# Pairwise interactions of 32 embeddings: first loads on one queue, rows picked in four parts, new orders for each tile, adding DMAs for two stacks

### What does this kernel compute?

```python
e = jnp.stack([tbl_0[ids[:, 0]], tbl_1[ids[:, 1]], ..., tbl_31[ids[:, 31]]], axis=1)   # (512, 32, 64)
p = e[:, ROW_IDX]                                    # (512, 496, 64), all pairs of fields
q = e[:, COL_IDX]
z = jnp.einsum('bne,hne,bnh->bn', p, kernel, q)      # (512, 496); kernel is (64, 496, 64)
h = jnp.concatenate([z, dense_ctx], axis=1)          # (512, 512)
h = jnp.maximum(h @ W_top1 + b_top1, 0.0)            # 512 -> 512
h = jnp.maximum(h @ W_top2 + b_top2, 0.0)            # 512 -> 256
y = h @ W_top3                                       # 256 -> 1
```

### What was edited?

It has four parts. First, the numbers of the rows, the broadcast ids and the small tables are all issued on SyncE's queue, ahead of the pair kernel, and two small loads are merged into one; the tower's weights are issued only when the first tile's gathers have landed. Second, the eight fields of the first tile are picked in four parts of two rows instead of two parts of four; their matmuls write to other PSUM places, and two small VectorE operations take the place of product and reduction. Third, `ORDER`, `REDUCER`, `SHARE`, `HALVED_AFTER`, `TENSOR_STEPS`, `SCALAR_STEPS` and the places of block 2 are new in every tile. Fourth, in tiles 2 and 3 a DMA that adds to its target folds slices 48 to 63 of the first stack onto slices 32 to 47, and TensorE adds up 48 slices instead of 64.

```diff
-HOT_PARTS = 2
+HOT_PARTS = 4
...
 ORDER = [
-    [0, 1, 2, 3, 4, 18, 16, 17, 6, 7, 5, 19, 21, 8, 9, 20,
-     22, 10, 11, 23, 24, 25, 14, 15, 13, 27, 12, 26, 30, 29, 28, 31],
-    [0, 1, 16, 2, 18, 4, 3, 5, 17, 6, 19, 7, 21, 8, 9, 20,
-     22, 10, 11, 24, 25, 23, 15, 14, 12, 13, 27, 29, 30, 31, 26, 28],
-    [0, 1, 16, 2, 18, 4, 3, 5, 17, 6, 19, 7, 21, 8, 9, 20,
-     22, 10, 11, 24, 25, 23, 15, 14, 12, 13, 27, 29, 30, 31, 26, 28],
-    [1, 0, 2, 3, 4, 16, 5, 17, 6, 18, 7, 19, 21, 9, 8, 20,
-     22, 10, 11, 23, 24, 25, 13, 14, 15, 12, 27, 26, 29, 30, 31, 28],
+    [1, 0, 2, 3, 16, 5, 4, 6, 17, 7, 18, 19, 9, 21, 20, 24,
+     11, 10, 8, 27, 13, 23, 30, 12, 15, 14, 22, 31, 26, 29, 25, 28],
+    [4, 17, 5, 2, 1, 0, 16, 19, 7, 3, 18, 6, 21, 20, 9, 8,
+     24, 25, 23, 11, 22, 10, 13, 14, 15, 12, 27, 29, 26, 31, 30, 28],
+    [4, 17, 5, 2, 1, 0, 16, 19, 7, 3, 18, 6, 21, 20, 9, 8,
+     24, 25, 23, 11, 22, 10, 13, 14, 15, 12, 27, 29, 26, 31, 30, 28],
+    [17, 19, 5, 4, 16, 18, 0, 1, 3, 21, 6, 7, 9, 8, 2, 24,
+     20, 22, 10, 23, 12, 14, 11, 15, 13, 25, 30, 31, 27, 29, 26, 28],
 ]
 
 
 BLOCKS = [[0, 1, 3, 4, 16, 17, 6, 18], [10, 22, 11, 23, 12, 13, 14, 15],
-          [2, 5, 7, 19, 8, 20, 9, 21], [24, 25, 26, 27, 28, 29, 30, 31]]
+          [2, 7, 21, 5, 8, 19, 9, 20], [24, 25, 26, 27, 28, 29, 30, 31]]
 
 
 STACKED = [[0, 1], [0, 1], [0, 1], [0, 1]]
 
 
+
 REDUCER = [
-    "..V......VVVVVVV....VV...V.GVVVV",
-    "...V...V..VVVVVV...VG.....GVVVVV",
-    "...G...V..VVVVVG...VV.....VVVGVV",
-    "..G...G...GGVVVG....GG....VGGVVV",
+    "..V..V...V.VVVVV..VV..V....VVVVV",
+    "..VV...VV...VVVVVV........VGVVVV",
+    "..VV...VV...VVVVVG........GVGVVV",
+    ".VG......V.GGGVVG........GGVGVGV",
 ]
 SHARE = [
-    "00800000099997B800007D000709B758",
-    "0005000A0095D85C0007A00000A7419B",
-    "0007000700A4C66C0009A000009840AB",
-    "0040008000D83DD70000AB0000858742",
+    "00D00D000A0CAC6B008D00B00003025C",
+    "00DB0007C00066565D00000000B26B2C",
+    "00CD0007D0005C18C80000000077264D",
+    "00C000000C0B324BA000000009B42073",
 ]
 
 
-HALVED_AFTER = [{27: 23}, {20: 19, 26: 24}, {3: 0, 15: 15, 29: 26}, {}]
+HALVED_AFTER = [{}, {27: 23}, {17: 15, 26: 22, 28: 24}, {}]
+
+
+
+FOLD = 16
+FOLDED = {(2, 0): 7, (3, 0): 32}
...
 TENSOR_STEPS = [
-    {1: "t1", 12: "t2", 15: "s0 s0 s0 s0", 19: "t3", 20: "+t0", 26: "+t1", 28: "r2 s1", 31: "s1 s1 s1"},
-    {5: "-r3", 6: "-w0 -w1", 8: "t2", 9: "-w2", 12: "-w3", 14: "s0 s0", 15: "s0", 16: "s0", 17: "t3",
-     22: "r2", 25: "+t0", 28: "+t1", 30: "s1 s1", 31: "s1 s1"},
-    {5: "-r3", 6: "-w0 -w1", 8: "t2", 9: "-w2", 12: "-w3", 14: "s0 s0", 15: "s0", 16: "s0", 17: "t3",
-     22: "r2", 25: "+t0", 28: "+t1", 30: "s1 s1", 31: "s1 s1"},
-    {4: "-r3", 5: "-w0", 6: "-w1", 7: "t2", 8: "-w2", 10: "-w3", 11: "s0", 13: "s0", 16: "s0 s0",
-     19: "t3", 22: "r2", 28: "s1", 30: "s1 s1 s1"},
+    {3: "t1", 7: "t2", 12: "s0", 14: "s0 s0", 16: "s0", 19: "t3", 22: "+t0", 27: "r2", 30: "+t1",
+     31: "s1 s1 s1 s1"},
+    {4: "-r3", 5: "-w0", 8: "-w1", 11: "t2", 13: "-w2", 15: "-w3", 16: "s0", 18: "s0 s0 s0", 20: "t3",
+     23: "+t0", 26: "r2 +t1", 28: "s1", 29: "s1", 31: "s1 s1"},
+    {4: "-r3", 5: "-w0", 8: "-w1", 11: "t2", 13: "-w2", 15: "-w3", 16: "s0", 18: "s0 s0 s0", 20: "t3",
+     23: "+t0", 26: "r2 +t1", 28: "s1", 29: "s1", 31: "s1 s1"},
+    {3: "-r3", 4: "-w0", 6: "-w1", 9: "t2", 11: "-w2", 12: "-w3", 16: "s0 s0", 17: "s0 s0", 18: "t3",
+     26: "r2", 27: "s1", 30: "s1 s1 s1"},
 ]
 SCALAR_STEPS = [
-    {0: "c0", 2: "c1 c2 c3 t1", 4: "c4", 7: "c5 c6", 10: "t2", 13: "c7", 14: "s0", 15: "t3", 16: "+t0 c8",
-     17: "c9", 18: "+c0 +c1", 22: "+t1 +c2 r2", 24: "+c3", 29: "+c4", 31: "s1"},
-    {1: "-r3 c5", 4: "c6 -w1 t2", 7: "-w2", 9: "c7 -w3", 10: "c8 c9", 13: "s0 +c0", 15: "t3", 17: "r2",
-     19: "+c1", 22: "+t0 +c2", 23: "+c3 +t1", 25: "+c4", 31: "s1"},
-    {1: "-r3 c5", 4: "c6 -w1 t2", 7: "-w2", 9: "c7 -w3", 10: "c8 c9", 13: "s0 +c0", 15: "t3", 17: "r2",
-     19: "+c1", 22: "+t0 +c2", 23: "+c3 +t1", 25: "+c4", 31: "s1"},
-    {1: "-r3", 3: "-w1 t2", 4: "c5", 6: "c6", 9: "-w2", 10: "-w3 c7 c8", 14: "s0", 15: "t3", 17: "c9",
-     19: "r2", 29: "s1"},
+    {0: "c0 c1 c2 c3 c4", 1: "t1", 3: "c5", 7: "t2", 10: "c6", 13: "c7 c8 s0", 14: "t3", 18: "c9",
+     20: "+t0 r2", 21: "+c0 +c1", 22: "+c2 +t1 +c3", 30: "+c4", 31: "s1"},
+    {0: "-r3", 6: "c5", 7: "c6", 8: "-w1 t2 c7", 9: "c8 -w2", 10: "c9", 12: "+c0 -w3", 16: "s0 t3",
+     20: "+t0", 23: "+c1 r2", 24: "+c2 +c3", 25: "+t1 +c4", 31: "s1"},
+    {0: "-r3", 6: "c5", 7: "c6", 8: "-w1 t2 c7", 9: "c8 -w2", 10: "c9", 12: "+c0 -w3", 16: "s0 t3",
+     20: "+t0", 23: "+c1 r2", 24: "+c2 +c3", 25: "+t1 +c4", 31: "s1"},
+    {1: "-r3", 4: "c5 -w1 c6 c7 t2 -w2", 6: "-w3", 7: "c8", 8: "c9", 13: "s0 t3", 19: "r2", 30: "s1"},
 ]
...
-        hot_pick = qt[0:P, 1, :].rearrange("p (i h b) -> p i h b", h=HOT_PARTS, b=P)
+        HOT_PICKS = 4
+        hot_pick = qt[:, 1, :].rearrange("p (i h b) -> p i h b", h=HOT_PARTS, b=P)
 
         def hot_tmp(i):
-            return (h1_t[:, i % 2 * 2 * P:(i % 2 + 1) * 2 * P] if i % 4 < 2 else z[:, i % 2, :]).rearrange(
-                "p (j e) -> p j e", e=EMB)
-
-        def hot_place(i):
-            return ps_t[:, SLOTS - 1, i % 2 * BANK:i % 2 * BANK + HOT_PART * EMB]
+            return h1_t[:, i % 4 * EMB:(i % 4 + 1) * EMB]
+
+        def hot_bank(i):
+            return ps_t[:, 1 + i % 4 // 2, i % 2 * BANK:i % 2 * BANK + HOT_PART * EMB]
 
         def wait_emb(eng, t, g):
             places = range(GROUP * g, GROUP * g + GROUP)
...
-            sp.dma_start(ids_sb[:], ids).then_inc(ids_here, 16)
-            sp.dma_start(hot_sb[:], hot_rows).then_inc(hot_here, 16)
+            sp.dma_start(words_sb[:], id_words).then_inc(ids_here, 16)
+            sp.dma_start(hot_all.rearrange("p i b -> p (i b)"), hot_ids.partition_broadcast(P)).then_inc(hot_here, 16)
+            for i in range(0, NHOT, 2):
+                sp.dma_start(ring[:, HOT_RING + i // 2, :], hot_in[:, i:i + 2, :].rearrange("p i c -> p (i c)")
+                             ).then_inc(hot_table[i // 2], 16)
             sp.dma_start(ident[:], ident_in).then_inc(ident_here, 16)
             for c in range(NCHUNK):
                 load_kernel(c)
             sp.dma_start(dense_sb[:], dense).then_inc(dense_here, 16)
             wrap(0)
+
+            wait_emb(sp, 0, FIELDS // GROUP - 1)
             sp.dma_start(w1_sb[:], w1).then_inc(weights_here, 16)
             sp.dma_start(w2_sb[:], w2).then_inc(weights_here, 16)
             sp.dma_start(w3_sb[:], w3).then_inc(weights_here, 16)
...
+            def fold(t, c):
+                pool.wait_ge(mult_done, t * NP + max(ORDER[t].index(piece) for piece in BLOCKS[c]) + 1)
+                pool.dma_start(stack[:, EMB - 2 * FOLD:EMB - FOLD, :].rearrange("p e n -> p (e n)"),
+                               stack[:, EMB - FOLD:, :].rearrange("p e n -> p (e n)"),
+                               accum_op=ALU.add).then_inc(fold_done, 16)
+
             pool.wait_ge(ids_here, 16)
             for t in range(TILES):
                 for f in range(FIELDS):
                     if t or f not in HOT:
                         gather(t, f)
+                    for c in range(2):
+                        if FOLDED.get((t - 1, c)) == f:
+                            fold(t - 1, c)
                     for k in range(NP):
                         if t and HALVED_AFTER[t - 1].get(k) == f:
                             halve(t - 1, k)
             for t in range(TILES):
                 for k in range(NP):
+                    for c in range(2):
+                        if FOLDED.get((t, c)) == FIELDS and k == max(ORDER[t].index(piece) for piece in BLOCKS[c]):
+                            fold(t, c)
                     if REDUCER[t][k] == "G" and k not in HALVED_AFTER[t]:
                         halve(t, k)
...
-            act.dma_start(hot_all.rearrange("p i b -> p (i b)"), hot_ids.partition_broadcast(P)).then_inc(hot_here, 16)
-            for i in range(0, NHOT, 2):
-                act.dma_start(ring[:, HOT_RING + i // 2, :], hot_in[:, i:i + 2, :].rearrange("p i c -> p (i c)")
-                              ).then_inc(hot_table[i // 2], 16)
...
             def hot_rows_of(i):
 
                 dve.wait_ge(hot_step, 2 + i // 2 + 1)
+                if i >= HOT_PICKS:
+                    dve.wait_ge(hot_sum, i - HOT_PICKS + 2)
                 dve.tensor_tensor(
-                    hot_pick[:, i:i + 2, :, :],
+                    hot_pick[:, i % HOT_PICKS:i % HOT_PICKS + 2, :, :],
                     hot_high[:, i:i + 2, :].unsqueeze(2).to_broadcast([P, 2, HOT_PARTS, P]),
-                    hot_sb[0:P, 0:HOT_PARTS].unsqueeze(1).unsqueeze(3).to_broadcast([P, 2, HOT_PARTS, P]),
+                    hot_part.unsqueeze(1).unsqueeze(3).to_broadcast([P, 2, HOT_PARTS, P]),
                     ALU.is_equal).then_inc(hot_picked, 1)
 
-            def hot_product(i):
+            def hot_first(i):
 
```

(106 more changed lines are left out.)

### What did one profiled run look like?

The page is one execution under the profiler, slowest core; times in us unless marked ns, Lnnn a source line. Parts: engine busy times, 40 slices in busy tenths (PEclk is TensorE's granted clock), DMA queues, the critical chain, the costliest instruction groups (busy, mean ns, idle before and its releaser), DMA issues.

```text
span 225.2 us, 5750 instructions
## 1 busy us (share of the span) xinstructions
PE 201.5 (89%) x1848; PEld 117.7 (52%) x1848; DVE 182.8 (81%) x221; ACT 164.7 (73%) x1134; POOL 135.0 (60%) x169
## 2 busy tenths in 40 slices
PE   0399829899899999997999999998999999999996
PEld 0275314484357375662475655742582755633874
DVE  0488848989988787999998777999979548999951
ACT  2005512999999835998999637998999177999972
POOL 0777777777777777776776577677568304112500
PEclk9999985999999999999999999999999999999999
DMA  5999999111311111122111011131101000000000
GB/s 154 390 389 390 387 378 360 33 34 25 116 26 23 28 29 24 31 59 75 23 28 23 15 23 29 28 105 29 29 7 26 0 3 1 3 0 1 4 3 0
DMA packets 8767, 18.76 MB, mean 83 GB/s; under 512 B 3105, under 2 KB 3361, under 8 KB 8610
## 3 DMA queue, kind: packets, MB, share of 16 engines
q1 hardware_dynamic: 4178, 11.84, 14.1%
q0 software_dynamic: 3840, 3.94, 8.8%
q10 hardware_dynamic: 720, 2.62, 3.3%
HBM read 16.42 MB, written 0.00 MB: 73 GB/s over the span
## 4 chain that ended last, share of the span: by engine, by line
PE 49%; ACT 29%; POOL 7%; DVE 5%; DMA 5%; issue 4%; DVEq 0%; ACTq 0%
PE ps_t L660 27%; ACT ring L457 22%; POOL emb L370 7%; PE ps_z L675 6%; PE ps_q L693 5%; ACT laid_emb L423 3%; DVE stack L539 3%; PE ps_q L675 3%; PE ps_q L702 3%; DMA emb<-tbl,ids_sb 2%; DMA ids_sb<-ids 2%; PE ps_q L643 2%; ACT qt L405 2%; DVE z L556 1%; PE ps_t L733 1%
## 5 line engine op out<-in xcount | busy, mean ns | idle before, releaser
L370 POOL DMA_INDIRECT emb<-tbl,ids_sb x120 | 114.5, 954 | 41.0 <-issue 34.7
L660 PE MATMUL ps_t<-k_sb,qt 64*128 64x512 f32 (+1 forms) x512 | 127.2, 612 | 8.2 <-DVE stack L539 7.4
L457 ACT ACTIVATE ring<-ring 128x64 f32<-128x64 f32 x512 | 122.0, 245 | 3.6 <-DVE ring L547 3.6
L457 ACT ACTIVATION_READ_ACCUMULATOR ring<-ring 128x1 f32 x512 | 97.3, 190 | 0.0
L539 DVE TENSOR_TENSOR stack<-ps_t,laid_emb 128x1024 f32<-128x1024 f32 x64 | 76.1, 1218 | 16.4 <-PE ps_t L660 10.8
L547 DVE TENSOR_TENSOR ring<-ps_t,emb 128x1024 f32<-128x1024 f32 (+1 forms) x64 | 72.4, 1151 | 9.6 <-PE ps_t L660 9.0
L660 PEld LDWEIGHTS ps_t<-k_sb,qt 64*128 64x128 f32 x512 | 45.5, 190 | 56.1 <-issue 47.3
L384 POOL TENSOR_TENSOR ring<-ring 128x128 f32<-128x128 f32 (+17 forms) x45 | 20.3, 454 | 37.1 <-DVE ring L547 34.5
L675 PEld LDWEIGHTS ps_z<-ident,stack 64*128 64x128 f32 x512 | 34.9, 140 | 8.4 <-issue 7.8
L675 PE MATMUL ps_z<-ident,stack 64*128 64x64 f32 x512 | 35.1, 223 | 0.4 <-ACT zt L415 0.4
L675 PE MATMUL ps_q<-ident,stack 64*128 64x64 f32 x512 | 35.1, 223 | 0.0
(11 more groups left out here) (46 smaller groups left out, 61.8 us busy)
## 6 DMA issues: line engine op xcount, KB each, us to landing
k_sb<-k_in SPq DMA_DIRECT2D x11, 512.0 KB, 14.0
ring<-hot_in ACTq DMA_DIRECT2D x4, 512.0 KB, 8.6
emb<-tbl,ids_sb POOLq DMA_INDIRECT x120, 2.5
emb<-emb SPq DMA_DIRECT2D x4, 480.0 KB, 2.9
k_sb<-k_in SPq DMA_DIRECT2D x3, 448.0 KB, 17.2
w_sb<-w SPq DMA_DIRECT2D x1, 1024.0 KB
k_sb<-k_in SPq DMA_DIRECT2D x2, 480.0 KB, 17.5
emb<-hot_ids ACTq DMA_DIRECT2D x1, 512.0 KB, 4.9
```

Source lines behind the costliest of these rows:

```text
L370: pool.indirect_dma_start(emb[:, t % 2, f, :], None, tables[FIELD_AT[f]], bass.IndirectOffsetOnAxis(ap=ids_sb[:, t, f:f + 1], axis=0),).th ...
L457: last = act.activation(src, src, ACT.Copy, accum_out=z[:, t % 2, col:col + 1])
L660: last = pe.matmul(ps_t[:, n % SLOTS, half * BANK:half * BANK + w], qt[on, t % 2, s * P:(s + 1) * P], k_sb[on, kcol[piece]:kcol[piece] + w ...
```

### How fast was the old version?

| | |
|---|---|
| median of 3 runs | 226.34 us (224.52 to 226.63) |
| profiled execution | 227.04 us, its span 225.2 us |
| TensorE (PE) busy | 201.5 us, 89% |
| VectorE (DVE) busy | 182.8 us, 81% |
| ScalarE (ACT) busy | 164.7 us, 73% |
| GpSimd (POOL) busy | 135.0 us, 60% |
| bytes by DMA | 18.76 MB, 13.81 MB of them in the first 40 us |
| granted TensorE clock, mean | 0.985 of full |

### What was predicted before the run?

From about 48 us on TensorE was taken to bound the kernel. 226.3 - 4.4 (folds) - 2.4 (first tile's wait) - 1.5 (shares and orders 1, clock half a microsecond) = 218.0 us, range 213.5 to 223.5 us.

### What happened to the run time?

The edit saved 5.4% of the run time.

The changed kernel takes 212.8 us (median of 4 runs, 212.46 to 213.17) against 225.85 us before (4 runs beside them). By the medians that is 13 us less. The ratio measured over the runs is 0.946, with a 95% interval of 0.943 to 0.949, a little higher than the quotient of the two medians (0.942); by it the gain is 12.3 us.

What follows compares the result with a forecast made beforehand.

Steps and rivals of the forecast that it cites:

- the folds: First stack of tiles 2 and 3: adding 16 of 64 slices by DMA saves TensorE 2.2 us each, 4.4 us together.
- the first tile's wait: TensorE stands 3.4 us before 33.55 us; seven pieces, not five, ahead of the first needing fields to 21 save 2.4 us.
- the start: Before the first pieces: shorter product and reduction against doubled comparison and later kernel chunks; given nothing.
- the later tiles: New shares and orders, counted together as 1 us.
- the clock: TensorE at a full clock at about 36 us, counted as half a microsecond.
- the gathers keep their pace: First tile's gathers: claimed to run at an unchanged pace, with no gain counted.
- some 8 us before its result is read: Adding DMAs in tiles 2 and 3: about 8 us left before TensorE reads the folded slices, at about 1.2 us a piece.
- My case for a slower kernel: 1 MB adding DMAs over 15 us, TensorE waits, gathers queue: 5 us lost at each, about 231 us; slower chance 0.05.

### Why the prediction fell short of the gain

The prediction said 218.0 us (213.5 to 223.5), 3.7% less than 226.3; the kernel took 212.8 us. By the ratio of 0.946 that is 5.4% less, or 214.0 us from 226.3, just inside the range; the median itself lies 0.7 us below its lower end. The direction was right, and so were the mechanisms of the folds and of the first tile's wait; that the start is worth nothing was wrong. The sum of the terms came out too small: 8.3 us forecast, 12.3 to 13 measured. One term was too large (the folds) and four were too small (the first tile, the start, the later tiles, the clock).

**The main cause of the gain is that TensorE no longer stands still.** Its idle time fell from 23.7 to 14.3 us, its busy time by 4.4 us. The largest single part is the order of the first tile: with that tile's tables alone put back, the changed kernel took 218.1 us instead of 212.8 (4.0 us more by the ratios), and in the traces the end came 4.9 us later. This holds a lower clock, which came back with the old order. In the old order the sixth piece needs the embeddings of field 21. The group with that field was laid out only at 31.45 us in the kernel before, because the gathers come one after another at 1.25 us each. VectorE waited for it, then TensorE for VectorE. In the new order the first piece with this need is the eighth. VectorE's wait before it is 0.30 us instead of 3.30.

**The wait of the first tile: mechanism right, size about right, but not the whole of that tile.** I had counted two more pieces of 1.2 us each ahead of the wait, 2.4 us. With the one piece moved back to the sixth place the kernel took 215.0 us, 1.9 to 2.2 us more than the changed one. The rest of the 4 to 5 us is in the other moves of that tile, which were not taken apart.

**"The start itself is worth nothing": wrong, it is worth 1 to 2 us.** I weighed the picking of the eight fields, where shorter steps and longer comparisons cancel, and the later kernel loads. The picking was read rightly as far as it went: the first multiplication of a piece starts at 21.4 us before and 21.6 after. But with the old orders the wait of the first tile is not bound by the picking. It is bound by the gathers, which wait for the row numbers. The step that failed is "the gathers keep their pace": they start 3.2 us sooner, and at the sixteenth, which the wait hangs on, 1.8 us of this are left in the changed kernel and 2.5 with the new start alone. The numbers took 5.11 us to land in the kernel before and 1.90 us in the changed one. With the new start alone the kernel took 223.8 us against 226.1, and its trace stayed 2.05 us ahead through all tiles. The 2.2 us hold some clock: two of its four runs kept the clock whole (222.6 us), and the other two (225.2 us) were only 1.0 us under the runs of the kernel before with the same clock. What the start is worth with the new orders was not tried; there VectorE waits only 0.30 us for the gathers, and with gathers 1.8 us later it would wait up to that much longer, by my estimate. In the kernel before, a load of 512 KB was issued on the other queue in the same instant as the row numbers. The Trainium skill, "DMA: Bandwidth & Descriptors", section "Issuing engines are not separate DMA queues", says that transfers started by different engines run on the same 16 DMA engines and interleave. The two landing times fit this, if the small load had to share with the large one; no run separates it from the merging of two loads.

**The folds: mechanism right, twice too large.** I added the busy time of the two halves of the stack sums, 35.1 + 35.1 us. But the two halves, on different rows of TensorE, are busy over the same time. One microsecond of the kernel before shows it; count, duration in ns (least, median, most), first and last start in us:

```profile
L675 PE MATMUL ps_z<-ident,stack x19: 222/223/224, 45.8 to 47.0; 64*128 64x64 f32 x19
L675 PE MATMUL ps_q<-ident,stack x19: 222/223/224, 45.8 to 47.0; 64*128 64x64 f32 x19
```

Both halves have 19 matmuls in the same 1.2 us. A stack is therefore 35.1 / 8 = 4.4 us, a quarter of it 1.1 us, two folds 2.2 us. With the folds taken out, the traces parted by 1.02 and 0.98 us at the two folds, 2.0 us. The Trainium skill, "TensorEngine Tiling (Array Packing)", section "Key Properties", says that tiles of the array work independently and can load weights and multiply in parallel; the trace agrees in so far as each matmul of the kernel before shows for 0.22 us and its partner in the other half starts at most 0.04 us later. Whether the array works on both at once or by turns is not shown, and the sum does not need it: a pair takes 0.06 us. So TensorE does pace these tiles, as I had argued: the removed work came off the time nearly in full, only there was half as much of it. (The medians give 1.9 us and the ratios 1.1.)

**The folding DMA is slower than I assumed, and only just in time.** I gave it some 8 us before its result is read. The page of the changed kernel, DMA issues: count, KB each, median us from issue to landing:

```profile
stack<-stack POOLq DMA_DIRECT2D x2, 1024.0 KB, 7.4
```

The first is issued at 129.16 us and so lands at about 136.6; TensorE takes up its sums again at 136.8 and comes to the part that needs it at about 137.5. The second is issued at 173.60 and lands at about 181; the part that needs it begins at 182.2. No wait appears. My case for a slower kernel, DMAs of over 15 us, was a factor of two away.

**New orders and shares in the later tiles: 1 us forecast, about 4.4 measured.** This is a difference of two experiments and not one of its own. Between the kernel with the new start alone and the one with only the first tile as before lie 5.7 us by the medians and 6.6 in the traces. Of these 0.2 are already there when the second tile begins and 2.0 are the folds. The waits of TensorE and of its weight loads from 48 to 208 us in the kernel before, in us, times, longest:

```profile
PE ps_z L683 <- ACT ring L457: 2.5, 3, 1.3
PE ps_t L660 <- DVE stack L539: 2.1, 6, 0.5
...
PEld ps_z L683 <- DVE z L556: 3.8, 2, 2.1
PEld ps_t L660 <- ACT zt L411: 3.6, 5, 1.3
```

and of the changed kernel:

```profile
PE ps_t L691 <- DVE stack L570: 0.7, 3, 0.3
...
PEld ps_t L691 <- ACT qt L436: 1.8, 4, 0.5
```

Line 683 (718 in the changed kernel) turns the reduced rows of a tile; its waits for ScalarE's and VectorE's reductions are gone, since the rows are now reduced by the time that TensorE comes to them. TensorE's idle time from 48 to 208 us fell from 5.45 to 1.37 us, 4.1 us, which is close to the 4.4. I had read from the profile that TensorE is the limit in these tiles and stopped there. The stretches in which it stands at times were in the same view: 14.70 of 16 us busy from 96 us, 15.05 from 144 us. Which of the moved steps gave how much was not tried.

**The clock: about 1 us or more, forecast half of one.** In the kernel before, TensorE's granted clock fell to 1.2 GHz at 31.7 us, after a wait of 1.64 us and 1.5 us into one of 3.40 us, and rose to 2.4 GHz 6.8 us later; in the changed kernel it is 1.00 in every stretch. With four unused matmuls placed in those waits of the kernel before, the clock stayed whole and the kernel took 1.3 us less, of which the trace gives 0.9 us to the clock. In the kernel with the new start alone the runs with 6.8 us at half clock were 2.6 us slower than those with none, two runs each, with nothing else known of their waits; so the price is 0.9 us by the experiment and stays open above that. Nor is it a term of its own beside the others: in the kernel before it is part of what the start and the first tile's order cost. Half the clock for 6.8 us was in neither case a loss of 3.4 us: in the kernel before TensorE stood for the first 1.9 us of it, and VectorE sets part of the pace.

The parts in the traces: start 2.05, first tile 4.9, later tiles 4.4 + 0.2, folds 2.0; together 13.5 us. They add up to the distance of the last multiplications (215.7 and 202.2 us) because they are the steps of one chain of kernels, the clock within them; in another sequence the shares of start and first tile could differ.

### What carries over to other kernels?

Before adding the busy times of two groups of matmuls, look at whether they start at the same moments; groups on different rows of TensorE overlap, and the saving is that of one. Follow the wait at the front back to the very first load: here the small table of row numbers set when 120 gathers could start, and it landed late in the kernel that issued a large load on another queue at the same instant. And where an engine is busy for 97% on average, read the stretches one by one: the few tenths of idle time in each, summed over the tiles, were worth more (4.1 us) than the work that the folds took away (2.0 us).

### What did the runs show of the hardware that I had not expected?

- A load of 64 KB took 5.11 us to land beside a 512 KB load issued at the same time on another queue, and one of 67 KB took 1.90 us as the first on the one queue.
- An adding DMA of 1 MB within SBUF took 7.4 us from issue to landing, while the gathers behind it on the same queue went on (the next was issued at 130.45 us, 1.3 us after it).
- TensorE's clock was at half for 6.8 us in the kernel before, from 1.5 us into its second wait in tile 0, and for 3.4 us with the one piece moved, from 0.6 us after TensorE had taken up work again. Four unused matmuls in the waits kept the clock whole.
- The clock differs between executions of one kernel: with the new start alone it was whole in two of four runs, and with the one piece moved in four of six.
- With the same start code, the first multiplication came between 20.2 and 21.6 us and the sixteenth gather was issued between 23.46 and 24.31 us. With the old order of tile 0 a lead of 0.68 us at the first multiplication was gone behind that gather (place 5). With the new order, the changed kernel and the one without the folds differed by 0.68 us at the first multiplication and by 0.70 us at that gather, and the 0.68 us stayed until the first fold.
